# Eight unread bf16 products per step in the test-time-training loop of an eight-layer kernel

### What is the reference?

```python
def step(carry, x):
    W1_s, b1_s = carry
    xq, xk, xv, eta_mb = x
    Z1 = xk @ W1_s + b1_s
    grad = _ln_fused_l2_bwd(Z1, xv - xk, ln_w, ln_b)
    Attn1 = jnp.tril(xq @ xk.swapaxes(-1, -2))
    b1_bar = b1_s - jnp.tril(eta_mb) @ grad
    Z1_bar = xq @ W1_s - eta_mb * Attn1 @ grad + b1_bar
    last_eta = eta_mb[:, :, -1, :, None]
    W1_new = W1_s - (last_eta * xk).swapaxes(-1, -2) @ grad
    b1_new = b1_s - jnp.sum(last_eta * grad, axis=-2, keepdims=True)
    out = xq + _ln(Z1_bar, ln_w, ln_b)
    return ((W1_new, b1_new), out)
```

### What was edited?

A helper is added that issues matrix products of the bf16 identity with a 512-column operand, itself the bf16 identity read four times over. Its results go to PSUM bank 3, which nothing in the loop reads. Eight of them are issued in each step from the second on, after the outputs of the step before and ahead of the update. They wait for nothing and signal nothing.

```diff
--- before.py
+++ after.py
@@ -108,6 +108,13 @@
         out = n.xnT[:, :, 2 * g * P:(2 * g + 2) * P].rearrange("p c (t q) -> p t c q", t=2)
         src = n.ps[:, TURN_BANK + g % 2, :].rearrange("p (t c q) -> p t c q", t=2, c=DC)
         act.activation(out, src, ACT.Copy).then_inc(n.xnT_ready, 1)
+
+
+def stay_busy(pe, core, bank, times):
+
+    wide = spread_over(core.identb[:, :], 1, CH // P)
+    for _ in range(times):
+        pe.matmul(core.ps[:, bank, :].rearrange("p (a k) -> p a k", k=P), core.identb[:, :], wide, start=True, stop=True)
 
 
 def by_chunk(w):
@@ -1937,7 +1944,8 @@
         v_in_x = core.sem("t2_v_in_x")
         res_ready = core.sem("t2_res_ready")
 
-        Z_BANK, W_BANK, B_BANK, ROW_BANK, OUT_BANK = 0, 1, 2, 4, 6
+        Z_BANK, W_BANK, B_BANK, IDLE_BANK, ROW_BANK, OUT_BANK = 0, 1, 2, 3, 4, 6
+        IDLE_TIMES = 8
         z_and_qk = ps[:, Z_BANK, 0:NB * WQ].rearrange("p (a k) -> p a k", a=NB)
         z_of = z_and_qk[:, :, 0:TG * TD]
         loads = [(w_q[:, :, :], by_chunk(ins["L2_attn_q_wT"])), (w_k[:, :, :], by_chunk(ins["L2_attn_k_wT"])),
@@ -2122,6 +2130,7 @@
 
                         outputs_of_g(m - 1)
                         outputs_of_w(m - 1)
+                        stay_busy(pe, core, IDLE_BANK, IDLE_TIMES)
                     update(m)
                 outputs_of_g(STEPS2 - 1)
                 outputs_of_w(STEPS2 - 1)
```

### What did one profiled run look like?

How to read it: one execution, slowest core, us unless ns; L and a number is a source line. 1 busy time by engine, 2 the same in 40 slices (tenths; PEclk the granted TensorE clock), 3 DMA queues, 4 the chain that set the end, 5 groups by cost and what they waited for, 6 DMA issues and landing times. The chain is left out here.

```text
span 2680.1 us, 34490 instructions
## 1 busy us (share of the span) xinstructions
PE 2059.6 (77%) x12323; PEld 1490.6 (56%) x12323; DVE 1418.3 (53%) x3558; ACT 657.9 (25%) x1193; POOL 734.6 (27%) x1009
## 2 busy tenths in 40 slices
PE   4699999879935666389788888888856989975652
PEld 2344444657722565356657777777734654754442
DVE  4477764412246999933436666666686023245222
ACT  3255564112215333221110000000022211214220
POOL 4111110130050666213013333333300000006884
PEclk9699999889977999889895555555557995557997
DMA  3601200633120222100170000000001000045856
GB/s 106 134 2 49 49 1 2 223 106 107 60 76 26 71 74 76 40 0 1 44 117 1 1 1 1 1 1 1 1 0 34 0 10 0 1 135 135 189 99 143
DMA packets 112915, 141.93 MB, mean 53 GB/s; under 512 B 36423, under 2 KB 93292, under 8 KB 112748
## 3 DMA queue, kind: packets, MB, share of 16 engines
q1 hardware_dynamic: 97388, 112.46, 14.9%
q0 software_dynamic: 15360, 27.28, 5.0%
HBM read 96.66 MB, written 43.02 MB: 52 GB/s over the span
## 5 line engine op out<-in xcount | busy, mean ns | idle before, releaser
L708 DVE TENSOR_REDUCE a_negmax<-ps 128x1 f32<-128x512 f32 (+3 forms) x384 | 207.4, 556 | 82.9 <-PE ps L539 38.2
L1359 POOL TENSOR_TENSOR s_drive<-s_size,s_b_wide 128x1024 f32<-128x1024 f32 x64 | 150.9, 2359 | 137.9 <-DVE s_h L1514 70.6
L674 ACT ACTIVATE a_prob<-ps 128x1024 f32<-128x1024 f32 (+1 forms) x192 | 155.4, 811 | 109.8 <-PE ps L569 71.4
L1414 PE MATMUL ps<-ident,s_part 128*128 128x128 f32 x1024 | 130.3, 281 | 64.9 <-DVE s_part L1522 64.9
L1414 PEld LDWEIGHTS ps<-ident,s_part 128*128 128x128 f32 x1024 | 124.2, 195 | 75.6 <-DVE s_part L1522 70.8
L2083 PE MATMUL ps<-t_g,t_k_tok 128*128 128x16 f32 x512 | 119.0, 373 | 57.8 <-issue 57.8
L2017 POOL TENSOR_TENSOR t_k_tok<-t_packed,t_head_w 128x256 f32<-128x256 f32 x128 | 88.6, 714 | 254.2 <-PE ps L2086 254.2
L97 PE MATMUL ps<-ident,xn 128*128 128x128 f32 x256 | 52.2, 368 | 129.0 <-DVE xn L84 127.1
L2083 PEld LDWEIGHTS ps<-t_g,t_k_tok 128*128 128x128 f32 x512 | 113.9, 327 | 62.9 <-issue 62.9
L1514 DVE TENSOR_TENSOR_SCAN s_h<-ps,s_drive 128x1024 f32<-128x1024 f32 x64 | 146.6, 2290 | 2.6 <-POOL s_drive L1359 2.6
L2069 PE MATMUL ps<-t_wq,t_k_wide 128*128 128x48 f32 x512 | 121.9, 413 | 24.6 <-issue 22.9
(11 more groups left out here) (455 smaller groups left out, 4294.2 us busy)
## 6 DMA issues: line engine op xcount, KB each, us to landing
s_b_wide<-s_b_rows SPq DMA_DIRECT2D x32, 512.0 KB, 3.6
m_w_gu<-L_ffn_gate_up SPq DMA_DIRECT2D x64, 192.0 KB, 3.3
a_parts<-a_part SPq DMA_DIRECT2D x48, 128.0 KB, 2.0
a_q_stack<-a_parts SPq DMA_DIRECT2D x96, 64.0 KB, 2.9
a_k_stack<-a_parts SPq DMA_DIRECT2D x96, 64.0 KB, 2.9
m_w_d<-L_ffn_down SPq DMA_DIRECT2D x64, 96.0 KB, 3.7
m_w<-L_ffn_w13T SPq DMA_DIRECT2D x2, 2728.0 KB
m_xe_rows<-m_zeros SPq DMA_DIRECT2D x13, 384.0 KB, 5.7
```

Of the source, the lines that this page charges most:

```text
L674: act.activation(prob[:, s % 2, i % 2 * 2:i % 2 * 2 + 2, q0:CH], ps[:, bank:bank + 2, q0:CH], ACT.Exp).then_inc(exp_ready, 1)
L708: dve.tensor_reduce(negmax[:, g % 2, r, h, i:i + 1], ps[:, PIECE_BANK + every % 2, 0:w], AX.X, ALU.max, negate=True).then_inc(max_ready, 1)
L1359: pool.tensor_tensor(drive[:, s % 2, :], dtx[:, c, span(i)], b_wide[:, i % WIDE, :], ALU.mult).then_inc(drive_ready, 1)
L1414: mm = pe.matmul(y_at(t, s % DC), part[:, s % 2, t * P:(t + 1) * P], ident[:, :], start=False, stop=s % PER_B >= PER_B - DC, skip_group_ch ...
```

### How fast was the old version?

| | before |
|---|---|
| median of 3 runs | 2687.41 us |
| profiled execution, its own time | 2681.8 us |
| its span | 2680.1 us |
| TensorE busy | 2059.6 us (77%) |
| VectorE busy | 1418.3 us (53%) |
| ScalarE busy | 657.9 us (25%) |
| GpSimd busy | 734.6 us (27%) |
| mean granted TensorE clock | 0.784 |

### What happened to the run time?

New time over old: 1.0266, so slower.

| | before | after |
|---|---|---|
| median | 2686.55 us (4 runs, 2685.44 to 2690.76) | 2760.82 us (4 runs, 2740.74 to 2771.76) |
| ratio to before | | 1.0266, 95% interval 1.0241 to 1.0291 |
| span of the profiled execution | 2680.1 us | 2770.0 us |
| TensorE busy | 2059.6 us | 2199.7 us |
| VectorE busy | 1418.3 us | 1417.9 us |

The kernel became 74 us slower. The four runs after the change spread over 31 us, and the mean granted clock goes with them: 0.790 at 2771.76 us (the profiled one), 0.792 at 2759.51, 0.793 at 2762.13 and 0.800 at 2740.74. The new group in the page of the changed kernel is the fillers (line 117, the eight added products of each step), with no idle time of TensorE's products ahead of them. Beside them only the loads of weights grew, by their own loads; the other engines did the same work.

A forecast was written before the change was run, and what follows sets the result against it. Steps were taken as bound by the chain of gradient, update, short copy and loss, with TensorE at half clock; at a held full clock 63 steps times 2.1 us, about 130 us, off 2687 gave 2558 us, range 2535 to 2690.

The forecast's parts named there:

- the full-clock step: Loop step at full clock: update and loss shrink, 2.1 us comes off 8.69 us, and eight fillers (1.8 us) still fit.
- that the clock would hold: In the loop, fillers raise TensorE's clock early and 1.8 us of them per 6.6 us step keep it up; called less sure.
- The likeliest case: Clock held at full over the loop: 63 steps times 2.1 us, about 130 us less, so 2558 us.
- Two windows: Clock evidence: mean 0.75 within 1965 to 1967 us under dense wide products; 1.00 in a stage with TensorE 64% busy.
- the price at half clock: Fillers ahead of the update at half clock: 3.5 us less the 0.84 us gap adds about 2.7 us per step.
- The other side: Clock stays low in most loop steps: 64 times 2.7 us on top, 2855 us; chance of slower 0.19.
- a mix of the two clocks: Clock falls for a fraction of the loop's steps, which pay 2.7 us each; range 2535 to 2690 us.

### Why was the prediction wrong?

The prediction was 2558 us, in a range of 2535 to 2690; the kernel took 2760.82 us, against 2686.55 us before.

**The main cause.** Eight fillers (the added unread products of 512 columns) per step do not hold TensorE at full clock, and at half clock they do not fit where they were put. In 59 of the 63 steps with fillers in the profiled execution all eight ran at 1.2 GHz. They took 3.4 us in TensorE's order ahead of the update products that the whole step waits for. In 40 steps this made the step 10.93 us in place of 8.69; in the other 23 the clock rose for 3.41 us, late in the fillers or in the update behind them, and the step took about 8.6 us, hardly less than before the change. With the fillers cut to 128 columns each, same number and place, the kernel took 2686.57 us, no change; with four of 512 columns it took 2719.34 us, at a granted clock of 0.50 from 1450 to 1950 us.

**What was right: the full-clock step.** The prediction took 2.1 us off a step at full clock, to 6.6 us, with eight fillers still fitting ahead of the gradient. With 64 fillers put into each of four steps to bring the clock up, the step behind each, with eight, ran entirely at full clock, took 6.58 or 6.59 us, and had TensorE idle for 0.32 or 0.33 us between the fillers and the update.

**The step that failed: that the clock would hold.** The likeliest case was a clock that rises early and stays up. It did rise early, in the first step with fillers. But it rose for 3.41 us at a time, 23 times in the profiled loop, and fell again while TensorE was busy with the narrow loss and output products, before the next fillers. Such a rise gives back 2.3 us (10.93 less 8.64), where a step wholly at full clock would give back 4.3 (10.93 less 6.59), because the fillers themselves still run at half clock. Even when the clock was brought up by 64 fillers in one step it did not stay: behind all four such bursts it fell in or close behind the loss products one step later, and that kernel took 2800.06 us in its one run. With sixteen fillers in the first twelve steps and eight after, the kernel took 2747.46 us, at a mean clock of 0.55 from 1600 to 1950 us; there the clock was already down when the first eight ran, so that run shows only that the start did not change what followed.

**Why the evidence for it misled.** Two windows were used. One, of 2 us, held a rise of the clock under products of 256 and 512 columns, but these had been running since 1963.13, for nearly 3 us, and the rise in this loop came only with one burst in about three. The other was a stage at 1.00 with TensorE 64% busy, taken as a sign that partial work suffices. It was made mostly of 128-column f32 products, while most of the loop's own are 16, 17 and 48 columns wide; whether the width makes the difference was not tested by itself. Before the change this loop was 86% busy, and with four fillers 96% busy, both at 0.50: the busy share alone did not tell the clock. The Trainium skill, "TensorE: Matmul & The Clock Gate", section "Why this matters for your kernels", advises against long idle gaps of TensorE between bursts of matmuls if throughput is not to drop. In these traces the drops came without such a gap: the longest regular one is 0.84 us before the change and 0.36 us after, yet the loop before stayed at half clock, and with eight fillers the clock fell after each of its 23 rises.

**A term that was mis-sized: the price at half clock.** The prediction took 3.5 us of fillers less a gap of 0.84 us, 2.7 us per step. Measured is 2.24 us: the eight take 3.37 us from the start of the first to the start of the update, and 1.13 us of that is free. Of the free time, 1.00 us is the gap: in the kernel before, the last output products start 2.73 us ahead of the update, and they need 1.73 us (1615.36 to 1617.09 with the change); the profile shows only 0.84 us as idle, since a matmul's shown length reaches past the start of the next one. The other 0.13 us is that the update's large group takes 1.66 us right behind the fillers (1609.53 to 1611.19) and 1.79 us behind a gap.

```profile
1606.93 1.89 PE L2114 MATMUL ps<-t_qT,t_w_wide 128*128 128x16 f32 x8
1609.66 1.86 PE L2083 MATMUL ps<-t_g,t_k_tok 128*128 128x16 f32 x8 [0.84 <-issue]
1611.45 0.38 PE L2086 MATMUL ps<-t_g,t_head_w 128*8 128x64 f32 x2
```

With four fillers a step took 9.22 us, 0.53 more than before, and the same 1.13 us free (1.66 less 0.53). The sum made from 2.24 us ahead of that run gave 2721 us, and 2719.34 was measured.

**The other side was named, its size was not right.** The prediction had 2855 us for a clock that stays low, in 64 steps at 2.7 us (which is 173 us and gives 2860; 63 steps of 2.66 us give 2855). It stayed low in most steps, but 23 of 63 had the 3.41 us at full clock that paid for their fillers: 40 times 2.24 us less 23 times 0.05 is 88 us, and the spans of the two profiled executions differ by 89.9. The medians differ by 74 us; the profiled execution is the slowest of the four, with the lowest mean clock. The range ended at 2690 because a mix of the two clocks was taken to come out near zero. It does only with far more full-clock time: sixteen fillers reached a mean clock of 0.89 and 2694.51 us in one run, as the full-clock step itself had grown to 7.82 us.

**What stays open.** In the profiled execution twelve fillers held the clock for 54.6 us and then lost it for the rest of the loop, down to 3.41 us per step, with steps of 10.24 us; the kernel took 2759.56 us. What decides between these two patterns was not found. Nor was it tried to make the loop's own products wider.

### What carries over to other kernels?

Work that is there only to lift the clock must fit into its gap at the low clock, since it starts out there and may stay there; here that allowed about 1.1 us. Eight products of 128 columns fitted and did not lift it; eight of 512 columns lifted it now and then and did not fit. Before such a change is trusted, look at the granted clock in windows of a microsecond around one step: here a mean of 0.56 was brief rises that ended before the next filler ran. This loop of narrow products was 86% busy by itself and 96% with four fillers per step, and ran at 1.2 GHz both times.

### What did the runs show of the hardware?

- With eight and with twelve fillers the full-clock stretches inside the loop were nearly all 3.41 us; with sixteen in one place most were 13.65 us, others 6.82 us.
- More fillers were not steadily worse: the times were 2686.57 (eight of 128 columns), 2719.34 (four of 512), 2760.82 (eight), 2759.56 (twelve) and 2694.51 us (sixteen, one run).
- Products of 512 bf16 columns followed each other every 0.427 us at half clock (1599.61 to 1600.89 us for three with the change) and every 0.216 us at full clock (1608.46 to 1611.91 us for sixteen, in the kernel with sixteen per step). The Trainium skill, "TensorE: Matmul & The Clock Gate", Part 1, gives 426.7 and 215.7 ns for this; the traces agree.
- The eight narrow products per step, with their weight loads, cost nothing measurable (ratio 0.9991 to 1.0011), though they stand ahead of the update in TensorE's order.
